# Accumulating the expert results in the output tensor, with padding rows left out by a bound

### Which function is being tuned?

```python
# last block; x is (16, 128, 256), E = 8 experts, the two best per token
h2 = _ln(a, ln2_g, ln2_b)
logits = h2 @ Wr + br
topv = jax.lax.top_k(logits, TOP_K)[0]
kmask = logits >= topv[..., -1:]
w = jax.nn.softmax(jnp.where(kmask, logits, -jnp.inf), axis=-1)
mid = jax.nn.gelu(jnp.einsum('bsd,edf->bsef', h2, e_w1) + e_b1, approximate=False)
eo = jnp.einsum('bsef,efd->bsed', mid, e_w2) + e_b2
moe = jnp.einsum('bse,bsed->bsd', w, eo)
return moe + a
...
x = x + _L1_ffn_ref(...)
```

### What was edited?

The tensor acc_d is gone; the rows of out take its place, seen as 2048 rows of 256. SyncE stores the first 15 tiles of X there, GpSimd the last one, in the place of its zero fill. The indirect DMAs have a bound: token numbers above NT - 1 are left out and are no error. The copy at the end and its semaphore are gone, and so are both fills of the padding rows.

```diff
-        acc_d = nc.dram_tensor("acc_d", (NT + BT, D), F32)
+        out_rows = out.rearrange("b s d -> (b s) d")
...
-                    for b in range(NB):
+                    for b in range(NB - 1):
                         sp.wait_ge(s_again, b + 1)
-                        sp.dma_start(acc_d[P * b:P * b + P, :], X[:, b, :]).then_inc(s_base, 16)
-                    sp.dma_start(acc_d[NT:NT + BT, :].rearrange("(h p) d -> p h d", p=P), zeros[:, :, 0:D]).then_inc(s_base, 16)
+                        sp.dma_start(out_rows[P * b:P * b + P, :], X[:, b, :]).then_inc(s_base, 16)
...
             sp.wait_ge(s_done, 1)
-            for g in range(NB // GT):
-                rows = slice(GT * P * g, GT * P * g + GT * P)
-                sp.dma_start(out[GT * g:GT * g + GT, :, :].rearrange("b s d -> (b s) d"), acc_d[rows, :]).then_inc(s_out_d, 16)
-            sp.wait_ge(s_out_d, 16 * NB // GT)
...
             def combine():

-                pool.wait_ge(s_base, 16 * (NB + 1))
-                pool.dma_start(acc_d[NT:NT + BT, :].rearrange("(h p) d -> p h d", p=P), zeros[:, :, 0:D]).then_inc(s_sum, 16)
+                pool.wait_ge(s_again, NB)
+                pool.dma_start(out_rows[P * (NB - 1):P * NB, :], X[:, NB - 1, :]).then_inc(s_sum, 16)
+                pool.wait_ge(s_base, 16 * (NB - 1))
...
                         for h in range(2):
-                            pool.indirect_dma_start(acc_d[:, :], row_of(tok_i[:, h:h + 1]), ysb[:, h, :], None,
+                            pool.indirect_dma_start(out_rows[:, :], row_of(tok_i[:, h:h + 1]), ysb[:, h, :], None,
+                                                    bounds_check=NT - 1, oob_is_err=False,
                                                     compute_op=ALU.add).then_inc(s_sum, 16)
```

More of the change, by code:

```diff
@@ L302, in build @@
         s_done = sem("s_done")
-        s_out_d = sem("s_out_d")
         xa = a["x"].rearrange("b s d -> s b d")
```

### What does the profiler show before the change?

How to read it: one execution, slowest core, us unless ns; L and a number is a source line. 1 busy time by engine, 2 the same in 40 slices (tenths; PEclk the granted TensorE clock), 3 DMA queues, 4 the chain that set the end, 5 groups by cost and what they waited for, 6 DMA issues and landing times.

```text
span 1087.4 us, 22926 instructions
## 1 busy us (share of the span) xinstructions
PE 954.2 (88%) x6714; PEld 768.2 (71%) x6715; DVE 562.2 (52%) x1412; ACT 569.8 (52%) x2248; POOL 417.2 (38%) x747
## 2 busy tenths in 40 slices
PE   5999999795878499999999999994269999999993
PEld 4788877553656377777777787773258888888882
DVE  3677888662333379999877777887210001101010
ACT  4677877410222176767676777772134444444442
POOL 4333325540322455545333433365442223233222
PEclk9999999898999699999999999996589999999997
DMA  7312131134556211111002200012464223343324
GB/s 245 127 64 73 50 107 45 58 117 141 181 169 191 79 40 36 40 34 39 2 1 89 93 16 10 10 62 85 165 182 124 39 39 70 90 121 80 81 39 106
DMA packets 66223, 90.78 MB, mean 83 GB/s; under 512 B 7317, under 2 KB 57065, under 8 KB 66089
## 3 DMA queue, kind: packets, MB, share of 16 engines
q0 software_dynamic: 17776, 42.63, 14.8%
q1 hardware_dynamic: 48376, 47.29, 13.6%
HBM read 53.23 MB, written 38.76 MB: 85 GB/s over the span
## 4 chain that ended last, share of the span: by engine, by line
PE 68%; DMA 7%; DVE 7%; issue 6%; POOL 5%; SPq 5%; ACT 1%; POOLq 0%; DVEq 0%; ACTq 0%
PE bank L1776 11%; PE bank L1785 11%; PE bank L1506 8%; PE bank L1533 7%; PE bank L1520 6%; DMA room<-xg_d 4%; PE bank L1549 4%; PE bank L1476 4%; POOL xg_d L664 3%; PE bank L1483 3%; PE bank L1491 3%; PE bank L1715 2%; DVE PT L971 2%; PE bank L1513 1%; PE bank L1542 1%
## 5 line engine op out<-in xcount | busy, mean ns | idle before, releaser
L801 ACT ACTIVATE Pr<-bank,negm 128x128 f32<-128x128 f32 x768 | 273.4, 378 | 53.4 <-DVE negm L964 48.3
L1776 PE MATMUL bank<-room,w 128*128 128x256 f32 (+1 forms) x672 | 156.3, 361 | 14.3 <-issue 12.0
L801 ACT ACTIVATION_READ_ACCUMULATOR Pr<-bank,negm 128x1 f32 x768 | 166.0, 216 | 0.0
L1423 DVE TENSOR_TENSOR room<-bank,b_cur 128x512 f32<-128x512 f32 x21 | 14.5, 692 | 262.6 <-PE bank L1785 243.1
L1776 PEld LDWEIGHTS bank<-room,w 128*128 128x128 f32 x672 | 122.5, 195 | 32.7 <-issue 14.0
L964 DVE TENSOR_REDUCE negm<-bank 128x4 f32<-128x512 f32 x192 | 131.0, 684 | 26.3 <-PE bank L1513 12.2
L971 DVE COPY PT<-bank 128x512 f32<-128x512 f32 x192 | 130.3, 679 | 19.2 <-PE bank L1520 13.5
L1520 PE MATMUL bank<-ident,Pr 128*128 128x128 f32 x768 | 110.6, 275 | 5.5 <-ACT Pr L801 5.5
L1506 PE MATMUL bank<-room,Qt 32*128 32x256 f32 x768 | 108.7, 400 | 2.2 <-POOL room L575 1.1
L1533 PE MATMUL bank<-PT,Vpad 128*32 128x128 f32 x1536 | 102.5, 276 | 4.4 <-DVE PT L971 4.3
L1533 PEld LDWEIGHTS bank<-PT,Vpad 128*32 128x32 f32 x1536 | 76.7, 109 | 37.9 <-DVE PT L971 19.6
(11 more groups left out here) (258 smaller groups left out, 1708.0 us busy)
## 6 DMA issues: line engine op xcount, KB each, us to landing
w<-in_L_ffn_e_w POOLq DMA_DIRECT2D x16, 1024.0 KB, 7.7
yg_d<-zeros SPq DMA_DIRECT2D x31, 256.0 KB, 2.5
room<-xg_d SPq DMA_DIRECT2D x22, 265.0 KB, 2.7
room<-xg_d SPq DMA_DIRECT2D x22, 256.0 KB, 2.9
yg_d<-room SPq DMA_DIRECT2D x21, 256.0 KB, 2.1
ctx<-in_ctx SPq DMA_DIRECT2D x32, 128.0 KB, 2.0
xg_d<-zeros SPq DMA_DIRECT2D x16, 256.0 KB, 2.2
xg_d<-zeros SPq DMA_DIRECT2D x8, 265.0 KB, 2.9
```

The source lines that it names most:

```text
L801: i = act.activation(Pr[g % 2][:, j, :], ps_S[g][:, P * j:P * j + P], ACT.Exp, bias=negm[g][:, j:j + 1], accum_out=sums[p][:, h:h + 1])
L1776: m = pe.matmul(ps_h[f % 4][:, 0:n], w1[p][:, c, P * f:P * f + P], xgT[:, c, 0:n], start=(c == 0), stop=(c == DC - 1))
```

### How fast was the old version?

| | |
|---|---|
| time, median of 3 runs | 1092.09 us (1091.7 to 1092.7) |
| span of the profiled execution | 1087.4 us |
| TensorE matmul busy | 954.2 us (88%) |
| VectorE busy | 562.2 us (52%) |
| ScalarE busy | 569.8 us (52%) |
| GpSimd busy | 417.2 us (38%) |
| accumulating DMAs (L718) | 42, mean 1587 ns each |
| chain that ended last: TensorE, DMA, GpSimd | 68%, 7%, 5% of the span |

### What was expected?

TensorE sets the pace in the expert stage, except at the end and near 799 us. Copy 8.4 + padding 0.8 = 9.2 us; 1092.1 - 9.2 = 1082.9 us, between 1080.4 and 1085.2.

### Did it help?

Faster: a run takes 0.58% less time than it did.

| | before | after |
|---|---|---|
| time, median of 6 runs each | 1091.78 us | 1084.62 us |
| ratio, 95% interval | | 0.9942 (0.9926 to 0.9957) |
| span of the profiled execution | 1087.4 us | 1082.6 us |
| from the end of GpSimd's last instruction, which signals s_done, to the end of the span | 9.4 us | 3.7 us |
| from the start of the last accumulating DMA to that point | 4.0 us | 3.0 us |

The ratio is 6.3 us on 1092.09 (4.7 to 8.1), where 9.2 were forecast; it puts the time at 1085.8 us, just outside the range that ended at 1085.2. Gains in this text are taken from the ratios; the medians in the table differ by a little more, 7.2 us, and one of the six executions of the changed kernel took 1089.15 us. The kernel became faster, by some 2 to 3 us less than forecast.

A forecast was written before the change was run, and what follows sets the result against it.

The forecast's parts named there:

- a closing that the kernel pays anyway: At the kernel's end, behind the copy's last landing: between 0.4 and 3.5 us may stay, taken as 1 us.
- the copy's term: At the kernel's end: removing the final copy, 9.4 us in which no engine computes, gains 8.4 us.
- Its own bounds for what follows the copy's last landing: At the kernel's end: writes take up to 7.1 us to land, fourth issue at 1079.9, leaving 0.4 to 3.5 us.
- The padding: Last half block's second accumulation, all 128 rows padding: up to 1.9 us fall away with the bound, 0.8 us taken.
- A second place: Near 799 us, two accumulations ahead of the expert weights TensorE awaits: gain or lose little, counted as zero.
- The way to a slower kernel: Six indirect instructions on the chain at 3.3 us instead of 1.55 add 10.5 us: 1094.2 us; chance of slower 0.02.

### Why the forecast gain was too large

**The main cause.** The kernel became faster because the final copy of 2 MB, which ran alone behind all computation, is gone. With the copy alone taken away, the accumulator kept and X stored to the output much earlier instead, the kernel took 1086.5 us, a ratio of 0.9944 to the kernel before; the whole change gave 0.9942 (and 0.9935 in a second, separate measurement). In three traces with a copy the span goes on for 9.1 to 9.7 us behind the last sum, in three without it for 3.6 to 3.7 us: the copy was worth 5.7 us.

**The direction and the place were right.** The prediction took the copy for the only thing under way in the last 9.4 us, and the second accumulation of the last half block for all padding. The trace before shows no other work there; and in the last two accumulations 131 of 256 rows become short packets with the bound (163 packets under 512 B instead of 32), which fits all 128 of the second and 3 of the first.

**The step that failed: how much of the end stays.** The prediction subtracted 1 us of the 9.4 us as a closing that the kernel pays anyway, and booked 8.4 us; 3.7 us stayed, so the copy's term was 2.7 us too large. Its own bounds for what follows the copy's last landing were 0.4 to 3.5 us. The upper one was misread: a transfer of 7.1 us that began at 1078.0 us at the earliest cannot land before 1085.1, which leaves 2.3 us at most. The DMA activity of the trace before ends at 1085.6 of 1087.4 us, so 1.8 us follow the last bytes. Even that number would have been too small, because GpSimd and SyncE differ in what follows them, and GpSimd's closing is the longer: with a 128 KB store of SyncE added behind the last sum, landing after 1.7 us, the span still ended 3.7 us behind it, and 2.0 us behind the store's landing. With the last wait moved from GpSimd to SyncE, the span ended 3.9 us behind GpSimd's last instruction. All traces fit an end that is the later of two: GpSimd's last instruction + 3.6 to 3.9 us, and SyncE's last transfer + about 2 us. By this reading GpSimd's closing ran beside the copy before the change and could not be seen; taking the copy away uncovered it. What the closing consists of, no trace shows.

The Trainium skill, Runtime: NRT & Kernel Launch, section on the preamble and postamble, lists what comes behind a kernel's own instructions: a barrier over all engines of about 1.5 us, a reset of semaphores of about 1.5 us, and a barrier with re-arming of the DMA rings of about 2 us. The trace agrees in that something stays when a kernel's last transfer goes, 3.7 us here, though no row names it; it does not agree with the full 5 us as part of this span, since only 1.8 us follow the copy's last bytes.

**The padding was mis-sized the other way.** Booked were 0.8 us. The last accumulating DMA's wait ends 1.0 us sooner with the bound (2.8 us after its start instead of 3.7 to 3.9), nearly as forecast. A second place was counted as zero without a reason: near 800 us TensorE waits for weights that GpSimd issues right behind two accumulations, and 187 of the 256 rows of these two are padding. The weights land 7.8 to 8.3 us after the last issue with the bound, 8.9 to 9.3 without. (TensorE's own idle time there was 8.4 us in the trace before; the 9.17 us that the prediction called its wait is the time to landing.)

Of these 1.2 us some 0.6 are left when the last accumulating DMA starts. A part is given back by the clock: after the wait TensorE is at the lower of its two levels, its first eight matmuls take 3.77 us in every trace, and the next four take 1.3 to 1.5 us without the bound and 1.6 to 1.9 with it. From the first accumulation to the end of the last sum three traces without the bound take 282.5 to 282.8 us, four with it 280.9 to 281.2: 1.5 us in all. Measured alone, the bound made the kernel 1.3 us faster, with an interval from 0 to 2.5 us.

**The sum as it came out:** 5.7 + 1.5 = 7.2 us, against 9.2 forecast and 6.3 (4.7 to 8.1) and 7.1 (5.6 to 8.7) measured. The two errors had opposite signs: the copy's term was 2.7 us too large, the padding's 0.7 too small.

**The way to a slower kernel did not happen.** It had each bounded instruction at 3.3 us or more; they stay at 1.54 to 1.72 us. Two register moves of 29 ns and some 0.1 us more of idle time came ahead of each pair.

**What the two first traces seemed to say.** The spans of the first trace before and the first after differ by 4.8 us only, less than the 6.3 and 7.1 us measured for the change, because the trace of before was an early one: its last scatter started at 773.6 us and landed after 3.6 us, against 775.8 and 4.9 in a second trace of the same kernel, and 775.1 and 779.4 with 4.5 each in two of the changed one. A difference appears from 265 to 285 us, where TensorE had just been idle for 9 to 10 us: the mean granted clock there was 0.82 and 0.73 of full speed in the two traces of before, 0.68 and 0.65 in the two of after. In the first of before eight matmuls at 273.6 us take 1.99 us, in the first of after the eight at 274.1 us take 3.74 us, the two clock levels (2.4 and 1.2 GHz). Which execution gets the higher level back sooner changes from one to the next (with the last wait moved to SyncE it was 0.73 again), and nothing that the change edits runs before 590 us.

### What carries over to other kernels?

When the last transfer of a kernel is taken away, don't count back from the end of the span: ask for every engine when its last instruction ends and what closing follows it, as an engine that finished early hides its closing behind the transfer, and it can then become the end. Before believing an offset of 1 or 2 us between two traces, look at whether it is already there ahead of the changed code, and take a second trace of the unedited kernel.

### What did the runs show of the hardware?

- Rows left out by the bound still make packets. The bound alone left the number of packets as it was and moved 1,280 of them, exactly the padding rows (21 blocks of 256 rows less 4,096 real ones), to below 512 bytes; the bytes fell by 1.30 MB, about 1 KB for each. Here is the packet line of the second trace of before, then that of the kernel with the bound alone:

```profile
DMA packets 66222, 90.78 MB, mean 83 GB/s; under 512 B 7316, under 2 KB 57064, under 8 KB 66088
```

```profile
DMA packets 66222, 89.48 MB, mean 82 GB/s; under 512 B 8596, under 2 KB 57064, under 8 KB 66088
```

- So an accumulating DMA of which nothing is left still takes its 1.55 us of GpSimd and ends its wait 2.8 us after its start, not at once; what falls away is about 1 us of 3.8.
- A store of 128 KB from on-chip memory, issued by SyncE, landed in 1.7 us, and so did most of the 15 tiles of X that the changed kernel stores (1.7 to 2.1 us). The Trainium skill, DMA: Bandwidth & Descriptors, section on the anatomy of one DMA, gives a DMA issued by GpSimd a fixed cost of about 2.0 us, mostly the confirmation of the last write. These stores of SyncE are below it with issue, transfer and landing together; the one tile of X that GpSimd stores, beside the last scatters, took 4.0 and 3.6 us in two traces of the changed kernel.
